# Low parts of the weights by a negative identity on TensorE, the rope sum in PSUM, squares on ScalarE, and a new order of work

### What is the reference?

```python
h = _L0_tok_ref(x, Wp, bp, g1, b1, g2, b2)        # patches: layernorm, @ Wp + bp, layernorm -> 36 tokens
h = jnp.concatenate([h, txt], axis=1)             # + 77 text rows = 113 rows of 256
h = h + _L0_attn_ref(_layernorm(h), ...)          # differential attention, 16 half heads of 16, rope, causal
h = h + _L0_ffn_ref(_layernorm(h), ...)           # fp4_linear(silu(fp4_linear(h, w_gate)) * fp4_linear(h, w_up), w_down)
# fp4_linear rounds both operands to a 4-bit grid with one scale for each 16 numbers; INTER = 704
# attention normalises q and k of each half head (rmsnorm) and each head's output (layernorm)
```

### What does the change do?

- The 9 low parts of the weights: VectorE's subtraction goes. TensorE multiplies the high part by a negative identity and adds it to the turned weights in PSUM (`w_minus`), and ScalarE copies the rest (`w_low`). The low parts of the hidden rows of sequences 0 to 2 are made in the same way (`h_minus`, `h_low`); those of sequence 3 stay with VectorE.
- The rope sum: VectorE's addition goes; TensorE turns the cosine part and the sine part into the same PSUM tile.
- The Newton step's square of the guess is taken by ScalarE, and the epsilon is added in the check itself: one VectorE instruction goes for each check.
- Loads: both patch halves, the columns, then the tokeniser's weights; the gate and up weights come last.
- All five lists of stages have a new order (the loads are shown whole, of the others the first lines of TensorE's).

```diff
+HT = (KI // 2 * T + 1) // 2 * 2
...
             def ln_check(s):
-                dve.wait_ge(on.ln_eps_added, s + 1)
-                dve.wait_ge(on.ln_guessed, s + 1)
-                dve.tensor_scalar(in_check[s][0:T], in_eps[s][0:T], in_guess[s][0:T], in_guess[s][0:T],
-                                  ALU.mult, ALU.mult).then_inc(on.ln_checked, 1)
+                dve.wait_ge(on.ln_gsquared, s + 1)
+                dve.tensor_scalar(in_check[s][0:T], in_mean[s][0:T, 1:2], LN_EPS, in_square[s][0:T],
+                                  ALU.add, ALU.mult).then_inc(on.ln_checked, 1)
...
             def qk_check(s):
-                dve.wait_ge(on.qk_guessed, s + 1)
-                dve.tensor_tensor(qm_half[s][0:T], qk_var[s][0:T], qm_guess[s][0:T], ALU.mult).then_inc(on.qk_checked, 1)
-
-            def qk_check_again(s):
-                dve.wait_ge(on.qk_checked, 2 * s + 1)
-                dve.tensor_tensor(qm_check[s][0:T], qm_half[s][0:T], qm_guess[s][0:T], ALU.mult).then_inc(on.qk_checked, 1)
+                dve.wait_ge(on.qk_gsquared, s + 1)
+                dve.tensor_tensor(qm_check[s][0:T], qk_var[s][0:T], qm_square[s][0:T], ALU.mult).then_inc(on.qk_checked, 1)
 
...
-            def w_low(g):
-                dve.wait_ge(on.w_high, g + 1)
-                for hi, lo, at, width, r in groups[g][2]:
-                    i = dve.tensor_tensor(lo, psum_as(weight_ps[g][0:r, at:at + width], hi), hi.bitcast(F32), ALU.subtract)
-                i.then_inc(on.w_low, 1)
-
...
-            def rope_sum(s):
-                dve.wait_ge(on.qk_cos, s + 1)
-                dve.wait_ge(on.qk_sin, 2 * s + 2)
-                after(dve, on.qkt_made, s - 1)
-                dve.tensor_tensor(qkr[s % 2][0:T, :], qkc[s % 2][0:T, :], qks[s % 2][0:T, :], ALU.add).then_inc(on.qk_roped, 1)
-
...
+            def minus():
+                act.wait_ge(on.ident_ready, 3)
+                act.activation(minus_ident[:], ident[:], ACT.Copy, scale=-1.0).then_inc(on.minus_ready, 1)
+
...
+            def ln_square_guess(s):
+                act.wait_ge(on.ln_guessed, s + 1)
+                act.activation(in_square[s][0:T], in_guess[s][0:T], ACT.Square).then_inc(on.ln_gsquared, 1)
+
...
+            def w_low(g):
+                act.wait_ge(on.w_rest, g + 1)
+                for hi, lo, at, width, r in groups[g][2]:
+                    i = act.activation(lo, psum_as(weight_ps[g][0:r, at:at + width], lo), ACT.Copy)
+                i.then_inc(on.w_low, 1)
 
...
+            def h_low(s, half):
+                act.wait_ge(on.ht_rest, s + 1)
+                after(act, on.down_made, s - 1)
+                b, c = hbanks(half), slice(0, KI // 2 * T)
+                act.activation(fh_lo[s % 2][:, b, c], ht_ps[:, b, c], ACT.Copy).then_inc(on.ht_low, 1)
 
...
+            def w_minus(g):
+
+                if g == 0:
+                    pe.wait_ge(on.minus_ready, 1)
+                    pe.wait_ge(on.wd_padded, 2)
+                pe.wait_ge(on.w_high, g + 1)
+                for hi, lo, at, width, r in groups[g][2]:
+                    mm = pe.matmul(psum_as(weight_ps[g][0:r, at:at + width], hi), minus_ident[0:r, 0:r], hi,
+                                   start=False, stop=True, skip_group_check=True)
+                mm.then_inc(on.w_rest, 1)
 
...
             def qk_turn(s):
-                pe.wait_ge(on.qk_roped, s + 1)
+                pe.wait_ge(on.qk_cos, s + 1)
+                pe.wait_ge(on.qk_sin, 2 * s + 2)
                 for c in range(2 * KD):
-                    mm = pe.transpose(qkt_ps[:, c, :], qkr[s % 2][0:T, c * P:(c + 1) * P], ident[0:T, 0:T])
+                    for part, first in ((qkc, True), (qks, False)):
+                        mm = pe.matmul(qkt_ps[:, c, :], part[s % 2][0:T, c * P:(c + 1) * P], ident[0:T, 0:T],
+                                       is_transpose=True, start=first, stop=not first)
                 mm.then_inc(on.qkt_made, 1)
...
+            def h_minus(s):
+
+                if s == 0:
+                    pe.wait_ge(on.hi_padded, 2)
+                pe.wait_ge(on.ht_high, 2 * s + 2)
+                for n in range(2):
+                    mm = pe.matmul(ht_ps[:, n, :], minus_ident[:], fh_hi[s % 2][:, n, :],
+                                   start=False, stop=True, skip_group_check=True)
+                mm.then_inc(on.ht_rest, 1)
+
...
         def sync_program(sp, s):
-            s.load_patches(1); s.load_patches(0); s.load_down(); s.load_lambdas(); s.load_values(); s.load_columns()
-            s.load_basis(); s.load_gate_up(0); s.load_text(1); s.load_text(2); s.load_tokeniser(1)
-            s.load_tokeniser(0); s.load_text(0); s.load_gate_up(1); s.load_projection(); s.load_rows(); s.load_text(3)
-            s.load_qk(); s.place_tokens(0); s.place_tokens(1); s.store(0); s.store(1); s.store(2); s.store(3)
+            s.load_patches(0); s.load_patches(1); s.load_columns(); s.load_tokeniser(1); s.load_tokeniser(0)
+            s.load_down(); s.load_text(2); s.load_basis(); s.load_text(3); s.load_projection(); s.load_text(0)
+            s.load_rows(); s.load_text(1); s.load_values(); s.load_lambdas(); s.load_qk(); s.load_gate_up(1)
+            s.load_gate_up(0); s.place_tokens(0); s.place_tokens(1); s.store(0); s.store(1); s.store(2); s.store(3)
...
         def tensor_program(pe, s):
-            s.warm(0); s.warm(1); s.warm(2); s.warm(3); s.warm(4); s.patch_turn(0); s.patch_turn(1); s.tokenise()
-            s.turn_projection(); s.token_turn(0); s.warm(5); s.warm(6); s.warm(7); s.turn_values(); s.token_turn(1)
...
+            s.warm(0); s.warm(1); s.warm(2); s.patch_turn(0); s.patch_turn(1); s.tokenise(); s.turn_projection()
+            s.token_turn(0); s.token_turn(1); s.warm(3); s.warm(4); s.warm(5); pe.wait_ge(on.token_gained, 2)
+            s.masks(0, 1); s.masks(0, 0); s.warm(6); s.warm(7); s.warm(8); s.turn_values(); s.x_turn(0); s.qk(0)
```

More of the change, by code:

```diff
@@ L171, in early_fusion @@
         in_mean, out_mean = each("in_mean", [P, 2]), each("out_mean", [P, 2])
[L172 to L175, removed]
+        in_shift, in_log, in_guess, in_square, in_check, in_rstd = (
+            each(f"in_{n}", [P, 1]) for n in ("shift", "log", "guess", "square", "check", "rstd"))
+        out_shift, res_log, res_guess, res_square, res_check, res_rstd = (
+            each(f"res_{n}", [P, 1]) for n in ("shift", "log", "guess", "square", "check", "rstd"))
         xn, x_t = pair("xn", [P, D]), pair("x_t", [P, KD, T])
         sq = sb("sq", [P, 2 * SH, HD + 1])
-        qk_var, qm_log, qm_guess, qm_half, qm_check, qm_rstd = (
-            each(f"qk_{n}", [P, 2 * SH]) for n in ("var", "log", "guess", "half", "check", "rstd"))
-        qkn, qkc, qks, qkr = (pair(f"rope_{n}", [P, 2 * D]) for n in "ncsr")
+        qk_var, qm_log, qm_guess, qm_square, qm_check, qm_rstd = (
+            each(f"qk_{n}", [P, 2 * SH]) for n in ("var", "log", "guess", "square", "check", "rstd"))
+        qkn, qkc, qks = (pair(f"rope_{n}", [P, 2 * D]) for n in "ncs")
         k_t, q_blk = pair("k_t", [P, KD, T]), pair("q_blk", [P, KD, SLOTS, T])
@@ L185, in early_fusion @@
         inv_sum, ratio = each("inv_sum", [P, NH]), each("ratio", [P, NH])
-        z_var, zm_log, zm_guess, zm_half, zm_check, zm_rstd = (
-            each(f"z_{n}", [P, NH]) for n in ("var", "log", "guess", "half", "check", "rstd"))
+        z_var, zm_log, zm_guess, zm_square, zm_check, zm_rstd = (
+            each(f"z_{n}", [P, NH]) for n in ("var", "log", "guess", "square", "check", "rstd"))
         w1 = sb("w1", [P, 2, NH, VD])
@@ L196, in early_fusion @@
         px_st, px_mean, px_used = sb("px_st", [P, 2, 6]), pair("px_mean", [P, 2]), pair("px_used", [P, PD], BF16)
-        px_bias, px_eps, px_log, px_guess, px_check, px_rstd = (
-            pair(f"px_{n}", [P, 1]) for n in ("bias", "eps", "log", "guess", "check", "rstd"))
+        px_bias, px_log, px_guess, px_square, px_check, px_rstd = (
+            pair(f"px_{n}", [P, 1]) for n in ("bias", "log", "guess", "square", "check", "rstd"))
         p_t = sb("p_t", [P, KP, PT * PR + 1])
@@ L203, in early_fusion @@
         st2, mean2 = pair("st2_", [P, 6]), pair("mean2_", [P, 2])
-        tok_eps, tok_log, tok_guess, tok_check, tok_rstd = (pair(f"tok_{n}", [P, 1]) for n in ("eps", "log", "guess", "check", "rstd"))
+        tok_log, tok_guess, tok_square, tok_check, tok_rstd = (
+            pair(f"tok_{n}", [P, 1]) for n in ("log", "guess", "square", "check", "rstd"))
         wv_raw, wproj_raw, basis_sb = sb("wv_raw", [P, KD, D]), sb("wproj_raw", [P, KD, D]), sb("basis_sb", [P, P])
@@ L404, in cosines @@
                 pool.wait_ge(on.qk_scaled, s + 1)
-                after(pool, on.qk_roped, s - 1)
+                after(pool, on.qkt_made, s - 1)
                 pool.tensor_tensor(blocks(qkc[s % 2][0:T, :], HD), blocks(qkn[s % 2][0:T, :], HD),
@@ L473, in patch_moments, with patch_check @@
                 dve.bn_aggr(px_mean[0][0:PR], px_st[0:PR]).then_inc(patch_moments_made[0], 1)
```

(92 more changed lines are left out.)

219 lines of the change are left out of this document (91 added, 128 removed).

### What did one profiled run look like?

The page is one execution under the profiler, slowest core; times in us unless marked ns, Lnnn a source line. Parts: engine busy times, 40 slices in busy tenths (PEclk is TensorE's granted clock), DMA queues, the critical chain, the costliest instruction groups (busy, mean ns, idle before and its releaser), DMA issues.

```text
span 123.0 us, 1827 instructions; the slowest of 8 cores (118.0 to 123.0 us)
## 1 busy us (share of the span) xinstructions
PE 96.4 (78%) x550; PEld 64.8 (53%) x550; DVE 91.6 (74%) x267; ACT 63.1 (51%) x155; POOL 46.5 (38%) x60
## 2 busy tenths in 40 slices
PE   0089308992796499999479997847999989989897
PEld 0033308861362264648237674524777768588883
DVE  0278299959869983789685779999619899999831
ACT  4573520153544977896494289665751625525020
POOL 6000831950604325570906130422212665854500
PEclk9999955899769999999975699995579999999999
DMA  2979899100000000000000000000000000001111
GB/s 64 240 231 223 204 326 326 58 0 10 4 12 5 0 3 0 0 0 0 0 5 0 3 0 0 0 0 8 0 0 0 0 0 0 3 3 42 39 38 38
DMA packets 5050, 5.79 MB, mean 47 GB/s; under 512 B 608, under 2 KB 4256, under 8 KB 5040
## 3 DMA queue, kind: packets, MB, share of 16 engines
q1 hardware_dynamic: 5040, 5.68, 16.8%
HBM read 5.14 MB, written 0.46 MB: 46 GB/s over the span
## 4 chain that ended last, share of the span: by engine, by line
DVE 35%; PE 34%; POOL 9%; ACT 8%; issue 8%; DMA 3%; SPq 0%; DVEq 0%; POOLq 0%; ACTq 0%
PE bank L1024 11%; PE bank L1058 6%; PE bank_a L1024 4%; DVE wf L653 3%; DMA px<-in_patches 3%; PE bank L1101 3%; DVE wgu_lo L664 2%; DVE wf L658 2%; ACT pt L956 2%; POOL wn L393 2%; POOL rope_s L420 2%; POOL wn L398 2%; PE bank L1134 2%; POOL rope_c L406 2%; DVE fh_lo L817 2%
## 5 line engine op out<-in xcount | busy, mean ns | idle before, releaser
L1058 PE MATMUL bank<-idle 128*128 128x512 bf16 x48 | 14.0, 445 | 6.6 <-DVE idle L455 6.6
L398 POOL TENSOR_TENSOR wn<-wf,w_scale 128x512 f32<-128x512 f32 (+2 forms) x8 | 9.1, 1140 | 22.3 <-DVE wf L658 22.3
L393 POOL TENSOR_TENSOR wn<-wf,w_inv 128x512 f32<-128x512 f32 (+2 forms) x8 | 8.5, 1084 | 13.7 <-DVE w_inv L649 13.7
L1058 PEld LDWEIGHTS bank<-idle 128*128 128x128 bf16 x48 | 5.2, 111 | 12.9 <-DVE idle L455 6.6
L1024 PE MATMUL bank<-wgu_hi,fx_hi 128*113 128x512 f32 (+1 forms) x24 | 10.3, 431 | 0.4 <-DVE fx_lo L771 0.4
L1101 PE MATMUL bank<-wqk_sb,x_t 128*113 128x512 f32 x16 | 9.0, 693 | 1.8 <-DVE rope_n L687 1.2
L1024 PE MATMUL bank<-wgu_lo,fx_hi 128*113 128x512 f32 (+1 forms) x24 | 10.0, 415 | 0.0
L1024 PE MATMUL bank<-wgu_hi,fx_lo 128*113 128x512 f32 (+1 forms) x24 | 9.8, 410 | 0.0
L907 ACT ACTIVATE wa<-wn 128x512 bf16<-128x512 f32 (+2 forms) x8 | 5.0, 632 | 8.5 <-POOL wn L393 8.5
L956 ACT ACTIVATE pt<-bank 113x904 f32<-113x904 f32 x8 | 7.0, 920 | 3.5 <-PE bank L1134 3.5
L440 POOL TENSOR_TENSOR h_quot<-h_hid,hb_inv 113x704 f32<-113x704 f32 (+2 forms) x5 | 6.7, 1331 | 4.1 <-DVE hb_inv L798 2.8
(11 more groups left out here) (179 smaller groups left out, 265.5 us busy)
## 6 DMA issues: line engine op xcount, KB each, us to landing
wf<-in_wgu SPq DMA_DIRECT2D x1, 768.0 KB, 12.1
wp_sb<-in_wp SPq DMA_DIRECT2D x2, 384.0 KB, 10.8
wf<-in_wdown SPq DMA_DIRECT2D x1, 704.0 KB, 6.6
wf<-in_wgu SPq DMA_DIRECT2D x1, 640.0 KB, 10.2
wqk_sb<-in_wqk_t SPq DMA_DIRECT2D x1, 512.0 KB, 7.4
out<-res SPq DMA_DIRECT2D x4, 112.0 KB
px<-in_patches SPq DMA_DIRECT2D x2, 216.0 KB
hx<-in_txt SPq DMA_DIRECT2D x4, 77.0 KB
```

The source lines that it names most:

```text
L393: pool.tensor_tensor(blocks(wn[:, pieces[n]], BLK), blocks(wf[:, pieces[n]], BLK), spread(w_inv[:, piece_blocks(n)], BLK), ALU.mult).then_ ...
L398: pool.tensor_tensor(blocks(wn[:, pieces[n]], BLK), blocks(wf[:, pieces[n]], BLK), spread(w_scale[:, piece_blocks(n)], BLK), ALU.mult).the ...
L1058: pe.matmul(warm_ps, idle_16[:, 0:P], idle_16[:], start=True, stop=True)
```

### How long did it take before?

| | us |
|---|---|
| time, median of 3 runs (lowest to highest) | 124.26 (124.18 to 124.35) |
| profiled execution's own time | 124.73 |
| span of its slowest core, core 7 | 123.0 |
| spans of all cores | 118.0 to 123.0 |
| PE / DVE / ACT / POOL busy on core 7 | 96.4 / 91.6 / 63.1 / 46.5 |

### What was expected?

The prediction took the front and VectorE, with 35% of the chain that ended last, to set the time. 124.3 - 3.5 (front) - 2 (VectorE) = about 119 us, predicted 119.0, range 115.0 to 123.3 us.

### What happened to the run time?

Change in run time: -6.3%.

| | before | after |
|---|---|---|
| time, median (lowest to highest) | 124.31 us (124.18 to 124.67) | 116.28 us (116.00 to 120.67) |
| span of the slowest core | 123.0 us (core 7) | 114.0 us (core 6) |

Four runs of each, taken side by side: the time after is 0.937 of the time before, with an interval of 0.931 to 0.942.

The account below looks back on a forecast made before the run.

Parts of the forecast that it names:

- second term: VectorE's offload to ScalarE and TensorE: about 5 us gained, 3 us taken off, so 2 us of the forecast gain.
- The front: Up to the first sequence's layernorm: early weights, weight pieces behind patches; 4 to 5 us earlier, about 1 us lost.
- The estimated start of 14 us: Tokeniser's product: begins near 14 us instead of 18.77, with weights loaded early and weight pieces behind the patches.
- VectorE, forecast 5 us gained less 3 lost: 14 us removed at its 35% chain share; 3 us off for three-step low parts, unshortened TensorE and postponed pieces.
- 14 us of work: Work leaving VectorE: 8.9 us of weights' low parts and rope sums, plus an estimated 5 us.
- the 5 us estimated for the rest: VectorE's smaller checks and three low parts of the hidden rows: an estimated 5 us leaving it.
- TensorE doesn't get shorter: TensorE, with 34% of the chain, stays as long; one reason for the 3 us taken off VectorE's gain.
- The other side, about 126 us: TensorE and ScalarE wait at each weight group, last low part and gate product late: about 126 us; chance of slower 0.13.

### Why was the prediction right in direction and range, and wrong in its second term?

The forecast was 119.0 us, from 115.0 to 123.3; the kernel took 116.28. The gain has two causes. The tokeniser's weights come earlier, so the front ends earlier; and TensorE's granted clock (1.00 is full speed) no longer falls as often behind it. On the slowest core the span went from 123.0 to 114.0 us: 4.50 us come from the front, where the tokeniser's product starts at 12.28 us instead of 18.77, and 4.50 from what follows, where the clock went from 0.89 to 1.00 in attention and from 0.93 to 1.00 behind it. In the mean of the eight cores the front gave 5.6 us and what follows 2.0. The forecast had the first cause and knew nothing of the second. That something like its second term of 2 us came about is luck: at an equal clock the offload that it priced gave nothing net.

- **The front, forecast 4 to 5 us earlier with about 1 us lost again, net 3.5: right in kind, too small.** The first q and k product came 4.50 us earlier on the slowest core, and with the loads of the old kernel put back alone, it came 6.26 us later and the time rose by 6.5 us. A shift of the front passes through whole, since attention has the same length with either load order (49.97 and 49.99 us); what the postponed weight pieces cost stands under the next point. The estimated start of 14 us was 1.7 too late; the product itself became 1.26 us longer, because nearly all of it now runs at a clock of 0.50, where the old one got back to full speed before its end.
- **VectorE, forecast 5 us gained less 3 lost: the step that failed.** It priced 14 us of work taken off by VectorE's share of the chain that ended last. The busy time fell by 8.7 us: the low parts of the weights and the rope sums left whole, but of the 5 us estimated for the rest the hidden rows' low parts gave 2.5 (3.5 to 1.0 us) and the checks little: those of q and k, two instructions of 191 and 190 ns before, are one of 376 now. In attention the busy time didn't fall at all (43.43 to 44.16 us), as the weight pieces postponed from the front fill what the offload frees. With the clock held up in the old kernel by 30 idle products alone (products of zeros in TensorE's pauses, whose result nobody uses), attention took 49.36 us, no longer than the 49.99 of the change: at the same clock the change brings nothing there. The offload is still needed, but as payment for the earlier front: with the old stages in the new order and the clock held at 0.97, attention took 59.46 us and the kernel 124.69.
- **"TensorE doesn't get shorter": wrong, and this is where the missing cause was.** TensorE's work grew (550 to 584 matmuls), but its stretches at the lower clock went. At 85 us in the old kernel the gate products came one each 0.43 us, after the change, at 78 us, one each 0.23, so 512 columns went by at 1.2 and 2.2 columns per ns. The Trainium skill, page "TensorE: Matmul & The Clock Gate", section "Part 1: The HAM clock gate (the "warmup" mystery)", names two clocks, 1.2 and 2.4 GHz, for an idle and a busy array. The traces agree with these two levels. The old kernel with only its pauses filled by the 30 idle products took 119.34 us, 0.967 of the old kernel beside it, which is about 4.1 us less (2.0 to 6.2). In its profile attention became 4.18 us shorter and the rest behind it 2.17, more than the 3.55 and 0.95 of the change. Nothing but TensorE's list in its pauses had changed there, so the clock accounts for what the change gained behind the front. One execution of the old kernel shows it without any edit: on a core whose clock stayed at 1.00, attention took 49.43 us, on the slowest, at 0.89, it took 53.54.
- **Why the clock holds after the change.** Partly by idle products: there are 48 before and after, but at other places, and 18 of them, around the beginning and at the end of attention, cost 2.3 us when they were taken out. Partly by real work: in the middle, from 40 to 70 us, TensorE is busy at least 9.3 us of 10 with or without them, where the old kernel had 8.2 to 8.9. It doesn't hold everywhere: four of the eight cores still have 0.83 from 70 to 80 us.
- **The other side, about 126 us, by TensorE and ScalarE waiting for each other at each weight group: a real danger, but not in this order.** With the new stages in the old order the kernel took 134.2 us, and TensorE waited 2.3 us for ScalarE's rounded weights that the negative identity subtracts. In the order of the change these waits come to 0.6 us. That such waits explain the whole of the 134.2 us isn't shown.

What the forecast took as one sum, 3.5 and 2, was by the two spans 4.50 and 4.50. Against the old kernel with its clock held, the change lost 0.63 us in attention and 1.2 behind the gate product (36.71 against 35.49 us). There TensorE now waits 2.6 us for ScalarE's low parts of the hidden rows, a wait that the old kernel's list doesn't have; that these waits are the 1.2 us is read from the two traces, and no run isolates it.

What stays open: whether the offload alone would gain in an order made for it, as one placement was tried and the order was made by hand; and what the old kernel would take with the new loads alone and its pauses filled, which no run tried.

### What carries over to other kernels?

Look at TensorE's granted clock by stage and on every core before pricing another engine by its share of the chain: a stretch at the lower clock can make other engines look like the limit, and filling TensorE's pauses with idle products is a cheap test, worth about 4 us here with no work taken off any engine. An offload and a new order can be worth something only together: alone, as placed here, the offload made the kernel 8% slower and the order 5%, both together made it 6% faster. Ask of every piece of work that is postponed where it lands, and add up that engine's busy time in the new stretch.

### What did the runs show of the hardware?

- TensorE's clock fell after short pauses, and not on every core. On the slowest core of the old kernel a pause of 1.79 us, soon followed by ones of 0.56 and 0.30, came before a clock of 0.50 from 64 to 69 us. On core 1 the same pauses, of 1.79, 0.55 and 0.31 us, brought no fall. With most of them filled none of the eight cores fell there. The section "HAM oscillation — how this bites in real kernels" of the page "TensorE: Matmul & The Clock Gate" of the Trainium skill describes waits of TensorE as the way in which the array falls back to the slower clock. The trace agrees that the fall comes behind waits, here shorter than those of its example, and core 1 shows that they don't bring it each time.
- Cores that run the same instructions fall at different places. Between 60 and 70 us of the old kernel cores 1 and 6 stood at 1.00, cores 0 and 2 at 0.83 and the other four at 0.66. The time is that of the slowest, so a lower clock on a single core is enough to set it.
- The tokeniser's product took 4.88 us in the old kernel and 6.14 in the new one on their slowest cores, but 3.21 us on the one core of the new kernel whose clock never fell; that core's first q and k product came at 23.97 us instead of 27.30.
